# Block 0's weight sums shared anew between VectorE and Pool, and the scaling of probabilities on ScalarE

## The edit

In block 0:

- f0: VectorE turns both halves of k0 into fp8 (in place, as 32-bit words) and Pool subtracts them, for groups 1 to 7; group 0 is as before. The second half of k0 has four buffers of its own (in the space of h2) instead of slots of the ring, which then holds two entries for a group and not three.
- f1: Pool forms S1 whole, S4 whole and the first half of S3; VectorE forms S2 whole and the second half of S3. Before, VectorE formed S1 and S2, and Pool S3 and S4.
- The bf16 copies of wp in DRAM come from 16 DMAs from DRAM to DRAM that Pool issues, two for each f1 stage; before, the ring's buffers were stored.

In all blocks the scaling of probabilities by the reciprocal of their sum is done by ScalarE (`normalise`), and VectorE makes the reciprocal alone. Cut to its core:

```diff
+    k0b = [nc.alloc_sbuf_tensor_at(f"k0b_{i}", [128, 4096], U8, offset=h2_at + 16384 + i * 4096) for i in range(4)]
...
-                entries += [(0, "qk", g), (0, "k0a", g), (0, "k0b", g)]
+                entries += [(0, "qk", g), (0, "k0a", g)]
...
-    stored = ("qk", "v", "wo", "k0a", "A11", "A21", "A22", "A12")
+    stored = ("k0a", "A11", "A21", "A22", "A12")
...
+    def w0_diff(g):
+        return (v_w0, 1) if g == 0 else (g_w0, g)
...
-                elif kind in ("qk", "v", "wo"):
-                    e.wait_ge(*landed(n))
-                    e.dma_start(dwps.ap()[wp_index(kind, i)], src.bitcast(BF16)).then_inc(s_st[n % NR], 16)
...
-            LAG = 4
+            LAG = 3
+
+            def load_k0b(g):
+                if g >= 4:
+                    e.wait_ge(*w0_diff(g - 4))
+                e.dma_start(k0b[g % 4][:], dk0b.ap()[g]).then_inc(s_k0b[g % 4], 16)
...
         @block.gpsimd
...
-            e.wait_ge(s_x[2], 16)
-            for n, (b, kind, i) in enumerate(entries):
-                if b == 0 and kind in ("qk", "v"):
-                    load_cast(n)
-            for s in range(NSG):
-                a11, a21, a12 = (ring[at[0, k, s] % NR][:].bitcast(F8) for k in ("A11", "A21", "A12"))
-                e.wait_ge(v_w1, 8 * s + 5)
-                e.tensor_tensor(a21, a11, a21, op=ALU.subtract, saturate=False).then_inc(g_w1, 1)
-                e.wait_ge(v_w1, 8 * s + 8)
+            def conv0(g):
+                n = at[0, "k0a", g]
+                e.wait_ge(v_w0, 2 * g + 1)
+                e.tensor_tensor(ring[n % NR][:].bitcast(F8), ring[n % NR][:].bitcast(F8), k0b[g % 4][:].bitcast(F8),
+                                op=ALU.subtract, saturate=False).then_inc(g_w0, 1)
+
+            def form_S1(s):
+                a21, a22 = (ring[at[0, k, s] % NR][:].bitcast(F8) for k in ("A21", "A22"))
+                e.wait_ge(v_w1, 6 * s + 2)
+                if s >= 2:
+                    e.wait_ge(p_w1, pw(0, s - 2, M5))
+                    e.wait_ge(s_stS[s % 2], 16 * (s // 2))
+                e.tensor_tensor(wS[s % 2][:], a21, a22, op=ALU.add, saturate=False).then_inc(g_S1, 1)
+
+            def form_S3(s):
+
+                a11, a21 = (ring[at[0, k, s] % NR][:].bitcast(F8)[:, 0:2048] for k in ("A11", "A21"))
+                e.wait_ge(v_w1, 6 * s + 3)
+                e.wait_ge(g_S1, s + 1)
+                e.tensor_tensor(a21, a11, a21, op=ALU.subtract, saturate=False).then_inc(g_S3, 1)
+
+            def form_S4(s):
+                a12 = ring[at[0, "A12", s] % NR][:].bitcast(F8)
+                e.wait_ge(v_w1, 6 * s + 6)
                 if s:
                     e.wait_ge(p_w1, pw(0, s - 1, M3))
                     e.wait_ge(s_stS[3], 16 * s)
-                e.tensor_tensor(wS[3][:], a12, wS[2][:], op=ALU.subtract, saturate=False).then_inc(g_w1, 1)
+                e.tensor_tensor(wS[3][:], a12, wS[2][:], op=ALU.subtract, saturate=False).then_inc(g_S4, 1)
...
+            form_S1(0)
+            form_S3(0)
+            for s in range(NSG):
+                form_S4(s)
+                if s + 1 < NSG:
+                    form_S1(s + 1)
+                    form_S3(s + 1)
+                for i in (2 * s, 2 * s + 1):
+                    e.dma_start(dwps.ap()[i], dwp.ap()[i]).then_inc(s_wps, 16)
...
         @block.scalar
...
+            def normalise(b, p):
+                n = 32 * b + p
+                f = first_col(b, p % 4)
+                e.wait_ge(v_rec, n + 1)
+                for hh in range(2):
+                    pr = Pb[n % 2][:, hh * 384 + f:hh * 384 + 384]
+                    col = 2 * (n % 2) + hh
+                    ins = e.activation(pr, pr, AF.Copy, scale=rec[:, col:col + 1])
+                ins.then_inc(a_p, 1)
...
                         if p >= 5 and p % 4 == 1:
                             av_evict(b, p // 4 - 1)
+                    normalise(b, p)
                     if p % 4 == 0:
                         if s:
                             f1_relu(b, s - 1, c12, v_c12, 0, 1)
...
         @block.vector
...
+            def conv0_halves(g):
+
+                n = at[0, "k0a", g]
+                for w, dma, count in ((ring[n % NR], *landed(n)), (k0b[g % 4], s_k0b[g % 4], 16 * (g // 4 + 1))):
+                    w = w[:].bitcast(U32)
+                    e.wait_ge(dma, count)
+                    e.tensor_scalar(w, w, 7, 0xB0B0B0B0, op0=ALU.logical_shift_left,
+                                    op1=ALU.bitwise_xor).then_inc(v_w0, 1)
...
+            def form_S3(s):
+
+                a11, a21 = (ring[at[0, k, s] % NR][:].bitcast(F8)[:, 2048:4096] for k in ("A11", "A21"))
+                e.wait_ge(v_w1, 6 * s + 3)
+                e.wait_ge(g_S1, s + 1)
+                e.tensor_tensor(a21, a11, a21, op=ALU.subtract, saturate=False).then_inc(v_S3, 1)
...
-                    if b == 0 and s + 1 < NSG:
-                        if p % 4 == 0:
-                            w1_step(s + 1, 0)
-                            w1_step(s + 1, 1)
+                    if b == 0 and p % 4 == 0:
+                        form_S3(s)
+                        if s + 1 < NSG:
+                            conv1("A21", s + 1)
+                            conv1("A22", s + 1)
+                    if b == 0 and p % 4 == 1 and s + 1 < NSG:
+                        conv1("A11", s + 1)
...
                     e.wait_ge(a_exp, 2 * n + 2)
+                    if n >= 2:
+                        e.wait_ge(a_p, n - 1)
                     cc = slice(2 * (n % 2), 2 * (n % 2) + 2)
-                    e.reciprocal(rec[:, cc], sums[:, cc]).then_inc(v_own, 1)
-                    own += 1
-                    e.wait_ge(v_own, own)
-                    for hh in range(2):
-                        pr = Pb[n % 2][:, hh * 384 + f:hh * 384 + 384]
-                        col = 2 * (n % 2) + hh
-                        ins = e.tensor_scalar_mul(pr, pr, rec[:, col:col + 1])
-                    ins.then_inc(v_p, 1)
+                    e.reciprocal(rec[:, cc], sums[:, cc]).then_inc(v_rec, 1)
+                    if p % 4 == 2:
+                        f1_c22(b, s)
                     if p % 4 == 3:
                         f1_c21(b, s)
                     if b == 0 and s + 1 < NSG:
-                        for k in ((2,), (3, 4), (5,), (6, 7))[p % 4]:
-                            w1_step(s + 1, k)
-                    if p % 4 == 2:
-                        f1_c22(b, s)
+                        if p % 4 == 2:
+                            form_S2(s + 1, 0)
+                        if p % 4 == 3:
+                            form_S2(s + 1, 1)
+                            conv1("A12", s + 1)
```

More of the change, by code:

```diff
@@ L136, in build_nc @@
     s_stS = [sem(f"dma_S_store{i}") for i in range(4)]
+    s_k0b = [sem(f"dma_k0b{i}") for i in range(4)]
+    s_wps = sem("dma_wp_cast")
     s_ob = [sem(f"dma_ob{i}") for i in range(4)]
@@ L172, in build_nc @@
     v_w2 = sem("dve_w2_conv")
-    g_w1 = sem("pool_w1_forms")
+    v_S3 = sem("dve_S3_half")
+    g_w0 = sem("pool_w0_diff")
+    g_S1 = sem("pool_S1")
+    g_S3 = sem("pool_S3_half")
+    g_S4 = sem("pool_S4")
     v_rope = sem("dve_rope")
     v_ttr = sem("dve_rowmax")
-    v_p = sem("dve_prob")
+    v_rec = sem("dve_rec")
+    a_p = sem("act_prob")
     v_mul = sem("dve_prod")
@@ L238, in build_nc @@
             "k0a": lambda: [(p_main, m0(0, 4 * i + 3) + 1)],
-            "k0b": lambda: [(v_w0, i + 1)],
             "w0": lambda: [(p_main, m0(b, 4 * i + 3) + 1)],
-            "A11": lambda: [(p_w1, pw(0, i, M1)), (v_w1, 8 * i + 7), (g_w1, 2 * i + 1)],
+            "A11": lambda: [(p_w1, pw(0, i, M1)), (v_w1, 6 * i + 6), (g_S3, i + 1), (v_S3, i + 1)],
             "A21": lambda: [(p_w1, pw(0, i, M7))],
             "A22": lambda: [(p_w1, pw(0, i, M4))],
-            "A12": lambda: [(p_w1, pw(0, i, M2)), (g_w1, 2 * i + 2)],
+            "A12": lambda: [(p_w1, pw(0, i, M2)), (g_S4, i + 1)],
             "w1": lambda: [(p_w1, pw(b, i // 7, i % 7))],
@@ L292, in load @@
                 src = {
-                    "k0a": lambda: dk0a.ap()[i], "k0b": lambda: dk0b.ap()[i], "w0": lambda: dw0.ap()[i],
+                    "k0a": lambda: dk0a.ap()[i], "w0": lambda: dw0.ap()[i],
                     "A11": lambda: dk1.ap()[i, 0], "A21": lambda: dk1.ap()[i, 1],
@@ L309, in store @@
                 if kind == "k0a":
-                    e.wait_ge(v_w0, i + 1)
+                    e.wait_ge(*w0_diff(i))
                     e.dma_start(dw0.ap()[i], src).then_inc(s_st[n % NR], 16)
-                elif kind in ("qk", "v", "wo"):
-                    e.wait_ge(*landed(n))
-                    e.dma_start(dwps.ap()[wp_index(kind, i)], src.bitcast(BF16)).then_inc(s_st[n % NR], 16)
                 elif kind == "A11":
-                    e.wait_ge(v_w1, 8 * i + 4)
+                    e.wait_ge(v_w1, 6 * i + 3)
                     e.dma_start(dw1.ap()[i, M1], src).then_inc(s_st[n % NR], 16)
                 elif kind == "A22":
-                    e.wait_ge(v_w1, 8 * i + 2)
```

(82 more changed lines are left out.)

## The computation

```python
x = L0_attn_query                       # 8 x 2048 x 1024
xn = _layernorm(x)
# attention: 16 heads of 64, rope on q and k, causal window of 250, softmax, out projection
s = _L0_attn_ref(xn, in_proj_w, out_proj_w)
# feed-forward with boolean weights: w = where(k, 1, -1)
h = concatenate([xn, -xn]); h = s0 * (h @ w(k0)); h = relu(h) * 2    # k0: 2048 x 4096
h = s1 * (h @ w(k1)); h = relu(h) * 2                                # k1: 4096 x 4096
h = s2 * (h @ w(k2))                                                 # k2: 4096 x 1024
x = x + s * silu(h)
```

## Where the time went without the edit

| | |
|---|---|
| time, median | 1714.47 us |
| the profiled execution, its time | 1708.92 us |
| the profiled execution, its span | 1707.4 us |
| TensorE (PE) busy | 1618.6 us, 95% of the span |
| VectorE (DVE), ScalarE (ACT), Pool busy | 825.8, 526.8, 148.1 us |
| PE busy from 20 to 60, 60 to 100, 100 to 140 us | 31.10, 35.22, 33.97 of 40 us |
| PE busy from 140 to 180, 180 to 220, 300 to 340 us | 23.28, 36.34, 33.29 of 40 us |
| PE busy from 500 to 900 us | 399.06 of 400 us |
| mean busy share of the DMA engines, 60 to 100, 220 to 260, 500 to 900 us | 0.91, 0.47, 0.41 |
| scaling of probabilities (L1034) | 85.9 us in 256, on DVE |
| eviction of transposed probabilities, 128x768 f16, on ACT (L754) | 0.739 us each |

### Its profile

One profiled execution on the slowest core, in us unless ns is written; L12 is line 12 of the kernel. 1 busy time (PEld: TensorE's weight loads), 2 busy tenths in 40 slices (PEclk: granted clock), 3 DMA queues, 4 the chain that ended last, 5 costly groups with the idle time before them and its releaser, 6 DMA issues.

```text
span 1707.4 us, 32832 instructions; the slowest of 8 cores (1697.5 to 1707.4 us)
## 1 busy us (share of the span) xinstructions
PE 1618.6 (95%) x12160; PEld 1081.6 (63%) x12160; DVE 825.8 (48%) x1742; ACT 526.8 (31%) x1080; POOL 148.1 (9%) x68
## 2 busy tenths in 40 slices
PE   4975999899999999999999999999999999999998
PEld 2433777678444478888644468888844458888853
DVE  5869888886135543344315553343413553333322
ACT  2211323333112243444202234443411233434411
POOL 0003343443000000000000000000000000000000
PEclk9998999989999999999999999999999999999999
DMA  8876445655453344434444244344444333343432
GB/s 214 224 183 230 153 149 181 204 197 149 136 173 103 109 148 145 141 124 137 137 148 136 99 144 141 124 137 140 133 140 143 119 112 128 126 133 126 126 127 82
DMA packets 71258, 247.72 MB, mean 145 GB/s; under 512 B 8512, under 2 KB 8640, under 8 KB 71104
## 3 DMA queue, kind: packets, MB, share of 16 engines
q1 hardware_dynamic: 66240, 228.85, 40.8%
q0 software_dynamic: 4864, 16.78, 4.7%
HBM read 203.66 MB, written 50.33 MB: 149 GB/s over the span
## 4 chain that ended last, share of the span: by engine, by line
PE 80%; DMA 6%; DVE 6%; issue 6%; POOL 1%; SPq 1%; ACT 1%; DVEq 0%; ACTq 0%; POOLq 0%
PE ps L648 41%; PE ps L672 12%; PE ps L550 10%; PE ps L577 5%; DMA ring<-k0b 4%; PE ps L527 3%; PE ps L563 2%; PE ps L495 2%; PE ps L510 2%; DVE ring L843 2%; PE ps L480 2%; DVE ring L851 1%; DMA ring<-wp 1%; POOL ring L434 1%; DMA ring<-k 1%
## 5 line engine op out<-in xcount | busy, mean ns | idle before, releaser
L648 PE MATMUL ps<-h,ring 128*128 128x256 f16 x6400 | 771.2, 275 | 0.3 <-issue 0.2
L648 PEld LDWEIGHTS ps<-h,ring 128*128 128x128 fp8e4 x6400 | 620.4, 98 | 101.6 <-issue 19.1
L743 ACT ACTIVATE P<-T,mng 128x384 f16<-128x384 f32 (+2 forms) x256 | 150.1, 587 | 440.6 <-DVE mng L1007 440.5
L1007 DVE CUSTOM_DVE_ANT_0 T<-ps,mask 128x384 f32<-128x384 f32 (+2 forms) x256 | 126.0, 529 | 293.2 <-PE ps L480 293.2
L550 PE MATMUL ps<-xn,ring 128*128 128x512 f16 x1024 | 236.2, 386 | 16.2 <-DVE ring L843 16.2
L672 PE MATMUL ps<-ring,h 128*128 128x512 fp8e4 x1024 | 226.0, 381 | 5.2 <-ACT g L814 5.2
L550 PEld LDWEIGHTS ps<-xn,ring 128*128 128x128 fp8e4 x1024 | 101.4, 99 | 142.6 <-issue 26.2
L672 PEld LDWEIGHTS ps<-ring,h 128*128 128x128 f16 x1024 | 99.9, 98 | 125.3 <-issue 7.6
L775 ACT ACTIVATE h<-ps,sg 128x512 f16<-128x512 f32 x128 | 87.9, 687 | 262.1 <-PE ps L550 262.1
L577 PE MATMUL ps<-xn,ring 128*128 128x512 f16 x512 | 121.8, 384 | 3.6 <-DMA ring<-wp 3.6
L451 POOL DMA_DIRECT2D ob<-x x32 | 17.7, 556 | 1218.7 <-ACT h L732 1077.9
(11 more groups left out here) (60 smaller groups left out, 1189.8 us busy)
## 6 DMA issues: line engine op xcount, KB each, us to landing
ring<-w1s SPq DMA_DIRECT2D x168, 512.0 KB, 3.4
ring<-k SPq DMA_DIRECT2D x64, 512.0 KB, 4.6
ring<-wps SPq DMA_DIRECT2D x48, 512.0 KB, 3.5
w1s<-ring SPq DMA_DIRECT2D x32, 512.0 KB, 7.0
w1s<-wS SPq DMA_DIRECT2D x24, 512.0 KB, 7.0
ring<-w0s SPq DMA_DIRECT2D x24, 512.0 KB, 4.5
xb<-x SPq DMA_DIRECT2D x16, 512.0 KB, 5.9
ring<-wp POOLq DMA_DIRECT2D x16, 512.0 KB, 9.1
```

The source lines that it names most:

```text
L648: ins = e.matmul(ps[bk][:, ab * 256:ab * 256 + 256], w[:, (ab * 16 + kc) * 128:(ab * 16 + kc) * 128 + 128], h1[:, form * HF + kc * 256:for ...
L743: e.activation(Pb[n % 2][:, cs], Tb[n % 2][:, cs], AF.Exp, bias=mng[:, col:col + 1], scale=-1.0, accum_out=sums[:, col:col + 1]).then_inc( ...
L1007: e.tensor_tensor_reduce(Tb[n % 2][:, hh * 384 + f:hh * 384 + 384], ps[4 + hh][:, f:384], mask[:, f:384], scale=-0.125, scalar=3.0e38, op0 ...
```

## Timing with the edit

The edit cost 1.6% of the run time.

The changed kernel takes 1736.13 us (median). Against the kernel before the ratio is 1.0155, with a 95% interval of 1.0134 to 1.0175: it is slower by about 26 us.

A forecast was written before the change was run, and what follows sets the result against it. The prediction took TensorE to bound the kernel, so that the change could act only in block 0. Its terms summed as 1709 + 20 - 10 = 1719 us, with 1 us for more DMA 1720 us, range 1697 to 1740.

The forecast's parts named there:

- phase A of block 0: In block 0's f0 part: shorter wait for weights, less what Pool's differences take from rope and h1 sums; -9 us.
- the start of the f1 products: Where block 0's fast products begin: most of the 10.4 us wait stays, as S2 waits for Pool's S1; about -1 us.
- the f1 stages: At each stage's start in block 0, the probabilities' wait grows about 2.5 us in each of 8 stages; +20 us.
- the later blocks: In blocks 1 to 3, ScalarE has room for the scaling; 0 us.
- more DMA: In block 0's stages, more DMA traffic was to add 1 us.
- the f0 tiles' wait for weights: TensorE's 16.2 us wait in block 0's f0 part, which the prediction said can shrink as operand pairs are fetched earlier.

## Afterwards

### Why the prediction was wrong in size

The prediction said that the time would rise a little (from 1709 to 1720 us): phase A of block 0 gains 9 us, the start of the f1 products 1 us, the f1 stages lose 20 us, the later blocks nothing, more DMA 1 us. The time rose by about 26 us, to 1736 us. The direction was right; one term had the wrong sign.

**The main cause.** Pool's sums and VectorE's sums and conversions in SBUF hold each other up, and the change put Pool's operations of 7.5 us where VectorE has work next that TensorE waits for (a sum of 0.42 us took 7.69 us beside one, half of S3 8.94 us in place of 2.28). Two of its moves carry the loss. With the f0 differences given back to VectorE alone, the kernel took 1716.6 us, about 18 us less. With S3 given back to Pool alone, it took about 16 us less. With both given back it took 1702.9 us, 0.48% less than the kernel before. The rest of the change is a gain of about 8 us, most of it at the end of block 0.

**Phase A, the step that failed: forecast -9 us, measured +14.8 us** (the last h1 sum ends at 156.04 us and not at 141.24). The prediction counted the f0 tiles' wait for weights, 16.2 us, as gained, and set only about 7 us against it for what Pool's seven differences of 7.5 us take from rope and the h1 sums. The wait for weights did go; the price was mis-sized, because the prediction did not follow the order in which the two engines wait for each other. The trace shows them taking turns. Pool's difference waits for VectorE's two conversions; it starts the moment they are done, just as VectorE goes on to its h1 sums; a sum of 0.42 us then takes 7.69 us; and the next conversions stand behind it in VectorE's program order. So a group takes Pool's 7.5 us and VectorE's part one after the other, 15.43 us. With VectorE making the difference in one pass of 4.42 us a group takes 11.29 us, and phase A ends at 138.4 us. The Trainium skill says of this pair of engines (Perfetto Trace Analysis, "Optimizing Scalar/DVE Operations") that moving work between them might not help, as they share a read port. The trace agrees: here it cost 18 us.

**The f1 stages: forecast +20 us, measured +20.3 us** between the first matmul of M6 and the first of f2 (266.4 to 286.7 us). The reason was right in the main: VectorE's half of S3 stands behind Pool's S4 and ahead of the reciprocal of a stage's first probabilities, and with S3 whole on Pool this stretch took 267.7 us. But the wait was to grow by 2.5 us in each of 8 stages, and it grew by 1.8: TensorE's waits for probabilities account for 14.6 of the 20.3 us (28.6 to 43.2). Nearly all of the rest is a term that the prediction does not have. The same matmuls kept TensorE busy for 243.4 us in place of 237.9, at a granted clock of 0.91 in place of 0.94; after a wait of 5.94 us, for one, the clock was at 0.50 for some 4 us. So that the number agrees to 0.3 us is in part luck.

**What lay behind the stages' wait.** It is the place of a reciprocal (VectorE's, for which ScalarE's scaling of the probabilities waits) behind work that Pool holds up, not the amount of work. With S3's half and the first two conversions put behind the first reciprocal alone, the kernel was slower still (ratio 1.0209), because the second step's reciprocal then waited, behind a conversion that S1 held up for 7.07 us. With the third conversion put behind the second reciprocal as well, the waits for probabilities fell from 43.2 to 8.0 us, the stretch to 252.8 us, and the time to 1704.22 us, though VectorE was held up nearly as long (its half of S3 took 8.26 us). Of the 33.9 us that this stretch gained, 20.2 are less idle time of TensorE, and 13.8 the same matmuls at a granted clock of 0.99 in place of 0.91. No run put the f0 differences back on VectorE and the reciprocals ahead together.

**The start of the products: forecast -1 us, measured -2.2 us** from the last h1 sum to M6.

**What the prediction missed.** The end of block 0 became 6.8 us shorter. Before the change VectorE waited there 21.64 us for f2 weights, and TensorE 5.17 us behind it; after it VectorE's wait is 14.73 us, and TensorE's is gone. The stores of the out projection's weights, which the change took from that place in the queue, are the likely reason: before, the queue waited 13.8 us for these weights to land, issued two stores from 456.49 us on, and the load of the f2 weights only at 463.61 us. No run changed the stores alone.

**The later blocks: forecast 0, measured 0.** TensorE is busy for 398.91 of 400 us from 500 to 900 us, as it was for 399.06. ScalarE's 138.8 us of scaling, over all blocks, fit in its idle time there. The 1 us forecast for more DMA in the stages cannot be told apart from the rest; the busy share of the DMA engines there rose from 0.56 to 0.71.

### What to carry to other kernels

Moving work from VectorE to Pool is not free where both work in SBUF: price it by what stands behind it in VectorE's program order while Pool holds the other engine up, here 7.5 us each time. Where the two hand work to each other in a loop, add their times, do not take the larger. A short operation on the critical path (here a reciprocal of 0.15 us) belongs ahead of whatever Pool may hold up; and when a wait is taken from one step, look at the next step's place in the queue before counting the gain. Look at TensorE's granted clock on both sides of a change as well: here, with the reciprocals put ahead, 20.2 us less idle time came with a stretch shorter by 33.9 us, since the matmuls ran at a higher clock as well.

### What the runs showed of the hardware

The hold-up hits small operations as well as large ones: a TENSOR_SCALAR on 128x3 f32 took 7.45 us (34.18 to 41.63) beside Pool's difference of the same 7.45 us, where one of that shape just before had taken 0.16 us, and delayed ScalarE's first f0 eviction, for which TensorE waited 10.8 us. It does not hit every operation: in the kernel with the first reciprocal ahead, a reciprocal of 128x2 f32 took 0.17 us at 286.82, within Pool's S4 (285.74 to 293.21), so "SBUF-to-SBUF work" is too wide a name for what Pool holds up.

The Trainium skill (SBUF — State Buffer, "Who interferes with whom") says that a VectorE operation in a two-port mode, or with two inputs in SBUF beside a Pool operation that reads SBUF, contends with Pool, and that whichever of the two is issued second waits for the whole instruction of the other. These traces agree: the half of S3 took 8.94 us beside S4 where a sum of that size takes 2.28 us alone, and Pool's half of S3 took 5.93 us beside VectorE's S2 where it takes 3.83 us alone, 2.1 us more.
